# Attention output: division after a round trip through memory, in place of PE transposes

## The edit

Before, each group's raw outputs (`o_raw`) are transposed on PE, divided on DVE by token, and when all four groups are there, transposed back (`onT`). After, each group's `o_raw` is written to `o_scratch` in DRAM; once all four are there, one load brings the outputs into a channel-by-token tile `oC` and one brings the sums, each repeated for 8 channels, into `sumC`. DVE takes the reciprocal of the whole 128 x 512 tile (`inv`, unit 7 of the next body), GpSimd multiplies, and the product with `w_out` moves from unit 5 to unit 9. SyncE's order changes with it.

```diff
 PLAN = {
-    1: [("o3", "prev"), None, ("q", "next")],
+    1: [None, None, ("q", "next")],
-    4: [("onT", "prev"), None, None],
-    5: [("out", "prev"), ("o0", "this"), None],
-    7: [None, ("kf", "next"), None],
+    7: [("inv", "prev"), ("kf", "next"), None],
-    9: [("o1", "this"), None, None],
+    9: [("out", "prev"), None, None],
-    13: [("o2", "this"), None, None],
 }
+            def write_o(g, b):
+                sp.wait_ge(o_raw_ready, 4 * b + g + 1)
...
+                sp.dma_start(o_scratch[P * g:P * (g + 1)], o_raw[:, :]).then_inc(o_written, 16)
+            def load_o(b):
+                sp.wait_ge(o_written, 64 * (b + 1))
...
+                raw = o_scratch.rearrange("(h w) t -> h w t", w=VW)
+                sp.dma_start(oC[:, :], raw[:, 0:HD, :]).then_inc(o_loaded, 16)
+                sp.dma_start(sumC[:, :], raw[:, HD:HD + 1, :].to_broadcast([H, HD, T])).then_inc(o_loaded, 16)
 # SyncE, a middle body
+                    write_o(3, b - 1)
                 load_m(1, b)
                 for n in range(2):
                     sp.wait_ge(parts_ready[n], b + 2)
                     write_scratch(n)
-                    store(b - 1)
+                    if n == 0 and kind != "first":
+                        load_o(b - 1)
+                load_m(2, b)
                 for n in range(2):
                     sp.wait_ge(scratch_written[n], 16 * NPROD * (b + 2))
                 slab(0, b + 1)
-                load_m(2, b)
+                write_o(0, b)
+                    store(b - 1)
                 slab(1, b + 1)
+                write_o(1, b)
                 load_m(3, b)
                 slab(2, b + 1)
+                write_o(2, b)
                 load_m(0, b + 1)
                 slab(3, b + 1)
 # DVE
+                elif name == "inv":
+                    dve.wait_ge(o_loaded, 32 * (b + 1))
+                    nc.vector.reciprocal(invC[:, :], sumC[:, :]).then_inc(inv_ready, 1)
 # GpSimd, between split(1, b + 1) and place_v(0, b + 1); hand_over(b) moves behind square(b + 1)
+            def normalise_o(b):
+                pool.wait_ge(inv_ready, b + 1)
+                nc.gpsimd.tensor_tensor(oT[:, :], oC[:, :], invC[:, :], ALU.mult).then_inc(oT_ready, 1)
 # after the last body
-            for name in ("o3", "onT", "out"):
-                use(name, B - 1)
+            use("out", B - 1)
```

More of the change, by code:

```diff
@@ L79, in rows_of, with build @@
     return slice(first, first + count)
-def build(nc, x, weights, cols, rows, rel_in, k_rel, ident, out, scratch, rel_scratch):
+def build(nc, x, weights, cols, rows, rel_in, k_rel, ident, out, scratch, rel_scratch, o_scratch):
     fp32, fp32r, i32 = mybir.dt.float32, mybir.dt.float32r, mybir.dt.int32
@@ L129, in build @@
         o_raw = sb("o_raw", [P, T])
-        rsum = sb("rsum", [P, 2, TB, 4])
-        o_n = sb("o_n", [P, TB, C])
+        oC = sb("oC", [P, T])
+        sumC = sb("sumC", [P, T])
+        invC = sb("invC", [P, T])
         oT = sb("oT", [P, T])
@@ L153, in build @@
         sh_tok = sh_ps[:, :].rearrange("p (j c) -> p j c", j=TB)
-        sh_heads = sh_ps[:, :].rearrange("p (j h w) -> p j h w", j=TB, w=VW)
         sh_m = sh_ps[0:16, 0:P]
@@ L191, in build @@
         m_made = sem("m_made")
-        o_made = sem("o_made")
-        onT_made = sem("onT_made")
         out_made = sem("out_made")
@@ L231, in build @@
         o_raw_ready = sem("o_raw_ready")
-        rsum_ready = sem("rsum_ready")
-        o_n_ready = sem("o_n_ready")
+        o_written = sem("o_written")
+        o_loaded = sem("o_loaded")
+        inv_ready = sem("inv_ready")
         oT_ready = sem("oT_ready")
@@ L308, in slab @@
                 load_slab(g)
+            def write_o(g, b):
+                sp.wait_ge(o_raw_ready, 4 * b + g + 1)
+                settle(sp)
+                if g == 0 and positive(b):
+                    sp.wait_ge(o_loaded, 32 * b)
+                    settle(sp)
+                sp.dma_start(o_scratch[P * g:P * (g + 1)], o_raw[:, :]).then_inc(o_written, 16)
+            def load_o(b):
+                sp.wait_ge(o_written, 64 * (b + 1))
+                settle(sp)
+                if positive(b):
+                    sp.wait_ge(oT_ready, b)
+                    settle(sp)
+                raw = o_scratch.rearrange("(h w) t -> h w t", w=VW)
+                sp.dma_start(oC[:, :], raw[:, 0:HD, :]).then_inc(o_loaded, 16)
+                sp.dma_start(sumC[:, :], raw[:, HD:HD + 1, :].to_broadcast([H, HD, T])).then_inc(o_loaded, 16)
             def store(b):
@@ L369, in body @@
             def body(kind, b):
+                if kind != "first":
+                    write_o(3, b - 1)
                 load_m(1, b)
                 if kind == "last":
+                    load_o(b - 1)
+                    load_m(2, b)
+                    write_o(0, b)
                     store(b - 1)
-                    load_m(2, b)
+                    write_o(1, b)
                     load_m(3, b)
+                    write_o(2, b)
                     return
@@ L383, in body @@
                     write_scratch(n)
-                if kind != "first":
-                    store(b - 1)
+                    if n == 0 and kind != "first":
+                        load_o(b - 1)
+                load_m(2, b)
                 for n in range(2):
@@ L397, in _ @@
             bodies(sp, body)
+            write_o(3, B - 1)
+            load_o(B - 1)
             store(B - 1)
@@ L412, in take_bank @@
                         done, count = m_low, 4 * of + int(before[1]) + 1
-                    elif before[0] == "o" and before[1].isdigit():
-                        done, count = o_n_ready, 4 * of + int(before[1]) + 1
                     elif before in ("q", "k"):
@@ L419, in take_bank @@
                         done = {"xnT": xnT_ready, "xaT": xaT_ready, "v": v_staged, "r": th_ready, "kf": relu_ready,
-                                "kv": kv_read, "onT": oT_ready, "out": y_ready}[before]
+                                "kv": kv_read, "out": y_ready}[before]
                     pe.wait_ge(done, count)
@@ L442, in use @@
             def use(name, b):
+                if name == "inv":
+                    return
                 take_bank(name, b)
@@ L468, in use @@
                     nc.tensor.transpose(sh_m, negmax[:, g % 2, :], idf[:, :]).then_inc(m_made, 1)
-                elif name == "onT":
-                    pe.wait_ge(o_n_ready, 4 * (b + 1))
-                    transposes(o_n[:, :, :].rearrange(flat), onT_made)
                 elif name == "out":
@@ L474, in use @@
                     by_token(oT, W_O, out_made)
-                else:
-                    pe.wait_ge(o_raw_ready, 4 * b + int(name[1]) + 1)
-                    transposes(o_raw, o_made)
             def max_tile_of(tile, b):
@@ L590, in read_av @@
                 if positive(n):
-                    act.wait_ge(o_made, n)
+                    act.wait_ge(o_written, 16 * n)
                 nc.scalar.copy(o_raw[:, :], av_ps[:, :]).then_inc(o_raw_ready, 1)
@@ L637, in read_out @@
                     ins, done = nc.scalar.copy(kv_sb[:, :, :], sh_tok), kv_read
[L638 to L642, removed]
                 elif name[0] == "m":
@@ L676, in _ @@
             read_av(STEPS - 1, B - 1)
-            read_out("onT", B - 1)
         @block.vector
@@ L755, in read_out @@
                     return
[L756 to L767, removed]
+                elif name == "inv":
+                    dve.wait_ge(o_loaded, 32 * (b + 1))
+                    if positive(b):
+                        dve.wait_ge(oT_ready, b)
+                    nc.vector.reciprocal(invC[:, :], sumC[:, :]).then_inc(inv_ready, 1)
             dve.wait_ge(x_first_loaded, 16)
@@ L815, in _ @@
             bodies(dve, body)
-            read_out("o3", B - 1)
+            read_out("inv", B - 1)
             read_out("out", B - 1)
@@ L919, in residual @@
                 nc.gpsimd.tensor_tensor(res_next[:, :, :], ffn[:, :, :], xb[:, :, :], ALU.add).then_inc(res_next_ready, 1)
+            def normalise_o(b):
+                pool.wait_ge(inv_ready, b + 1)
+                if positive(b):
+                    pool.wait_ge(out_made, b)
+                nc.gpsimd.tensor_tensor(oT[:, :], oC[:, :], invC[:, :], ALU.mult).then_inc(oT_ready, 1)
             def hand_over(b):
@@ L965, in body @@
                     split(1, b + 1)
-                hand_over(b)
+                if kind != "first":
+                    normalise_o(b - 1)
                 if kind != "last":
@@ L970, in body @@
                     square(b + 1)
+                hand_over(b)
+                if kind != "last":
                     x_and_bias(b + 1)
@@ L977, in _ @@
             bodies(pool, body)
+            normalise_o(B - 1)
 def kernel(L0_attn_x, L0_attn_ln_g, L0_attn_ln_b, L0_attn_w_qkv, L0_attn_b_qkv, L0_attn_w_rel, L0_attn_w_out,
@@ L1024 @@
     rel_scratch = nc.dram_tensor("rel_scratch", (NPROD * C, T), mybir.dt.float32, kind="Internal").ap()
```

(3 more changed lines are left out.)

## The program it belongs to

```python
xn = layernorm(x)
q, k, v = heads(layernorm(xn) * g + b) @ w_qkv + b_qkv
attn = softmax(q @ k.T * hd**-0.5 + rel_bias)     # per head, 512 x 512
o = attn @ v                                      # per head, 512 x 8
a = concat_heads(o) @ w_out + b_out
f = sigmoid(xr @ W_r.T) * (square(relu(xk @ W_k.T)) @ W_v.T)   # xr, xk: mixes of xn and xn shifted by a token
out = x + a + f
```

## Baseline

| what | value |
|---|---|
| time, 3 runs | median 494.6 us (491.32 to 495.07) |
| profiled execution | 494.74 us, span 493.0 us |
| busy over the span | PE 438.0, VectorE (DVE) 364.6, ScalarE (ACT) 334.3, GpSimd (POOL) 169.6 us |
| a stretch of 55.40 us in the middle | PE busy 53.08, DVE 45.13, ACT 43.18, POOL 21.95 us; 63 GB/s |
| chain that ended last | PE 68%, DVE 12%, DMA 6%; the transposes' line, L428, 5% |
| first matmul for batch 7's `xaT` (unit 0), for its gate `r` (unit 6), for its V (unit 8) | 381.8, 403.6, 411.0 us (the last of each set) |
| store of 256 KB, from issue to landing | median 4.6 us, shortest 2.2 us |

### Profiler output for the unedited kernel

One profiled execution on the slowest core, in us unless ns is written; L12 is line 12 of the kernel. 1 busy time (PEld: TensorE's weight loads), 2 busy tenths in 40 slices (PEclk: granted clock), 3 DMA queues, 4 the chain that ended last, 5 costly groups with the idle time before them and its releaser, 6 DMA issues.

```text
span 493.0 us, 9653 instructions
## 1 busy us (share of the span) xinstructions
PE 438.0 (89%) x2620; PEld 186.2 (38%) x2620; DVE 364.6 (74%) x714; ACT 334.3 (68%) x651; POOL 169.6 (34%) x284
## 2 busy tenths in 40 slices
PE   5752799999999999999999999999999999999984
PEld 3421433433443334433443444333443344333322
DVE  5943568787778877897779777887789778898701
ACT  2200267777777876788777877787678877777781
POOL 3540352354415360536235441536053623300000
PEclk9999999999999999999999999999999999999996
DMA  7444204111331114111411133011411141110000
GB/s 203 138 117 141 87 4 133 60 35 33 105 114 34 35 39 145 33 33 33 149 65 33 33 103 113 33 33 42 142 33 33 33 154 60 33 34 23 3 2 21
DMA packets 21092, 33.28 MB, mean 68 GB/s; under 512 B 2665, under 2 KB 10089, under 8 KB 21075
## 3 DMA queue, kind: packets, MB, share of 16 engines
q1 hardware_dynamic: 21075, 33.07, 21.7%
HBM read 15.83 MB, written 15.47 MB: 63 GB/s over the span
## 4 chain that ended last, share of the span: by engine, by line
PE 68%; DVE 12%; DMA 6%; SPq 5%; issue 4%; ACT 2%; POOL 1%; DVEq 0%; ACTq 0%; POOLq 0%
PE av_ps L525 23%; PE max_ps L499 22%; DVE negmax L736 11%; PE sh_ps L433 7%; PE sh_ps L428 5%; PE sh_ps L438 5%; PE sc_ps L513 4%; DMA scratch<-parts_k 3%; SPq L352 2%; SPq L276 1%; PE sh_ps L468 1%; ACT probs L583 1%; DMA rel_scratch<-rel_parts 1%; SPq L335 1%; DMA K<-scratch 1%
## 5 line engine op out<-in xcount | busy, mean ns | idle before, releaser
L736 DVE TENSOR_REDUCE negmax<-max_ps 128x1 f32<-128x512 f32 x512 | 324.7, 683 | 92.0 <-PE max_ps L499 90.5
L583 ACT ACTIVATE probs<-sc_ps 128x512 f32<-128x512 f32 x512 | 273.4, 603 | 63.3 <-PE sc_ps L513 61.5
L499 PE MATMUL max_ps<-K,Q 48*128 48x512 f32 x512 | 198.3, 469 | 28.2 <-DMA K<-scratch 11.2
L513 PE MATMUL sc_ps<-Q,K 50*128 50x512 f32 x512 | 193.9, 456 | 2.6 <-ACT probs L583 1.8
L499 PEld LDWEIGHTS max_ps<-K,Q 48*128 48x128 f32 x512 | 87.0, 190 | 158.5 <-DVE negmax L736 122.7
L525 PE MATMUL av_ps<-probs,V 128*32 128x512 f32 x1024 | 137.2, 608 | 2.9 <-ACT probs L583 2.9
L513 PEld LDWEIGHTS sc_ps<-Q,K 50*128 50x128 f32 x512 | 84.0, 185 | 13.9 <-ACT probs L583 8.9
L865 POOL TENSOR_TENSOR V<-v_stage,row_sb 128x32 f32<-128x32 f32 x128 | 28.2, 252 | 155.6 <-ACT v_stage L632 78.2
L649 ACT CAST nm_rows<-sh_ps 16x128 fp32r<-16x128 f32 x32 | 8.1, 252 | 39.2 <-PE sh_ps L468 39.2
L525 PEld LDWEIGHTS av_ps<-probs,V 128*32 128x32 f32 x1024 | 20.2, 108 | 36.6 <-ACT probs L583 30.7
L592 ACT COPY o_raw<-av_ps 128x512 f32<-128x512 f32 x32 | 18.8, 588 | 6.3 <-PE av_ps L525 5.5
(11 more groups left out here) (74 smaller groups left out, 327.2 us busy)
## 6 DMA issues: line engine op xcount, KB each, us to landing
scratch<-parts_q SPq DMA_DIRECT2D x24, 256.0 KB
scratch<-parts_k SPq DMA_DIRECT2D x24, 256.0 KB
Q<-scratch SPq DMA_DIRECT2D x62, 96.0 KB
K<-scratch SPq DMA_DIRECT2D x62, 96.0 KB
out<-y_sb SPq DMA_DIRECT2D x8, 256.0 KB, 4.6
Q<-nm_rows SPq DMA_DIRECT2D x64, 8.0 KB
x_all<-x SPq DMA_DIRECT2D x1, 768.0 KB, 7.9
rel_scratch<-rel_parts SPq DMA_DIRECT2D x3, 256.0 KB
```

Source lines behind the costliest of these rows:

```text
L499: nc.tensor.matmul(max_ps[:, bank(tile), :], Q[part, head // 2, i * P:(i + 1) * P], K[part, head // 2, :], start=True, stop=True).then_inc ...
L513: nc.tensor.matmul(sc_ps[:, bank(4 * s + i), :], K[part, head // 2, kt * P:(kt + 1) * P], Q[part, head // 2, :], start=True, stop=True).th ...
L583: nc.scalar.activation(probs[:, (4 * s + i) % RING, :], sc_ps[:, bank(4 * s + i), :], ACT.Exp, scale=SCALE).then_inc(probs_ready, 1)
L736: nc.vector.tensor_reduce(negmax[:, g % 2, col:col + 1], max_ps[:, bank(tile), :], AX.X, ALU.max, negate=True).then_inc(rows_maxed, 1)
```

## On the chip

Change in run time: +5.3%.

| | before | after |
|---|---|---|
| median, us | 493.8 (491.32 to 495.07) | 520.19 (517.07 to 520.97) |
| ratio, 95% interval | | 1.0529 [1.0467, 1.0591] |
| span of the profiled execution, us | 493.0 | 518.8 |
| mean granted PE clock, share of 2.4 GHz | 0.991 | 0.907 |

The change costs 5.3%; the forecast was a gain. The page of the changed kernel: busy time by engine, then busy tenths and granted clock in 40 slices, then the group of the new reciprocal (busy us, mean ns, idle before it); the last line is the clock of the kernel before.

A forecast was written before the change was run, and what follows sets the result against it. PE, busy 53.08 of 55.40 us, was taken to bound the middle of a batch. A net gain of 2 us a batch, about 16 over eight, and 9 lost at the end gave 494.6 - 16 + 9, near 488 us (478 to 499).

The forecast's parts named there:

- the block: On DVE: one added reciprocal over 512 columns, at 6 to 8 ns a column, 3 to 4.4 us in one piece.
- the price of what is removed: Mid-batch: five transpose sets, 2.95 us, plus four reciprocal and multiplication pairs on DVE; gain 3.6 us a batch.
- its standing: Behind the reciprocal PE still has about 3.6 us of work, so it stalls for 1 to 2 us.
- The loads: Issued near 289 us behind 768 KB of writes, landing near 296, just before the reciprocal's place near 297.
- The feared way to slower: Loads 3 us late every batch, DVE and PE standing: loss of 1 us a batch, with the end about 508 us.
- The end: Last copy to store: 7 us before, about 16 after with the round trip lying bare; 9 us lost.

## Review

### Why the prediction was wrong

**The main cause.** The change puts a reciprocal of 128 x 512, 3.33 us in one piece, on VectorE between the short reductions that free PE's three banks for the maxima. With 16 of the 512 columns and everything else kept, the changed kernel took 488.53 us instead of 520.19; with that one instruction added to the kernel before, it took 525.21 instead of 494.0 (the kernel before, timed beside it). Shown from both sides, the block costs 31 to 32 us, more than the whole loss of 26. The 488.53 us lie on the forecast of 488 by chance: the forecast had the block in it, and a much larger gain.

**The step that failed first: the price of what is removed.** The prediction held that PE bounds, being busy 53.08 of 55.40 us, so that what it does less counts at nearly full weight, and put five sets of transposes and four small divisions at 3.6 us a batch, 29 in all. Taking all of them out of the kernel before, with nothing in their place, shortened a body (the loop of one batch, 16 units of four maxima each) by about 0.8 us, and the kernel from 494.0 to 490.39. In the changed kernel with the short reciprocal a body is 1.4 us shorter (51.99 against 53.35 on average). In the first of the two, PE's busy time fell from 51.1 to 48.7 us a body, and over the span the time that PE stands before a maximum until VectorE has freed a bank rose from 9.5 to 20.8 us: much of the removed work lay where PE would otherwise have waited. VectorE's timeline in the changed kernel shows that pace in plain units:

```profile
297.30 2.48 DVE L751 TENSOR_REDUCE negmax<-max_ps 128x1 f32<-128x512 f32 x4 [0.30 <-PE max_ps L521]
300.08 2.68 DVE L751 TENSOR_REDUCE negmax<-max_ps 128x1 f32<-128x512 f32 x4 [0.30 <-PE max_ps L521]
```

Four reductions take 2.48 us and the gap between two units is 0.30, together 2.78; units whose reductions follow without a gap take 2.50. The unit that had the transposes back took 2.90 with them and 2.78 without. A busy share of 96% did not show that so little would be won. The chain of waits showed 0.59 us for a set, which is its length on the path, not what is won when it goes.

**The block was sized right, its standing partly by luck.** Forecast 3 to 4.4 us, measured 3.33. PE was to stand 1 to 2 us, and stands 1.97; but 3 to 4.4 us less the 3.6 us of work that PE was held to have left gives at most 0.8. At the block that starts at 305.70 PE had 2.0 us of work left, until 307.66, and the bank came free only when the first reduction behind the block had ended, near 309.6. A body without a fall of the clock is 2.3 us longer than with the short reciprocal (54.27 against 51.99). The loads were to land just before the reciprocal's place; in the loop they landed 3.2 us before it or earlier (at 302.40 for the one at 305.70), and it waited for none. The feared way to slower, loads that come late, did not happen; the 508 us given for it are not the sum of its own terms either, 494.6 + 8 + 9 = 512.

**The step that was missing: PE's clock.** The forecast had no term for it. After five of the seven blocks the granted clock fell from 2.4 to 1.2 GHz, for 3.4 to 10.2 us. Four of the bodies 1 to 6 had a fall and took 55.8 to 58.9 us against 54.27 of the two without, 10.7 us in sum. With the block cut in four the longest stand for VectorE was 0.9 us, and no fall was left in these bodies of the one execution traced; so there the falls hang on the standing in one piece. A stand that long is not the only thing that a fall follows: in its last body that execution had one of 50 us after two stands of 0.90 us, and the kernel without the division one of 26 us after none above 0.5 us in the 20 us before it. What brings these is open.

The Trainium skill, in "TensorE: Matmul & The Clock Gate", section "HAM oscillation — how this bites in real kernels", describes kernels whose waits bring the clock down over and over, and reckons the loss as half of the time spent at the lower clock. By that rule the 23.9 us of low clock in bodies 1 to 6 would cost 11.9 us, an estimate; the trace has 10.7, so it agrees within about a tenth.

**The end.** The prediction gave 9 us; it is 7.8, from 6.44 to 14.26 us between last copy and last store. With the short reciprocal it is 11.2 (483.52 - 472.27), so 3 us of the 7.8 are the reciprocal and 4.8 the trip through memory, net of the transposes and the division that it replaces.

**The sum, from the spans, by the forecast's terms.** 493.0 before. The work removed: 3.0 us gained up to the start of body 1 (1.1 with the short reciprocal, so that the rest is not shown to be the work), 8.1 in bodies 1 to 6 and 2.4 in body 7, 13.5 in all where 29 were forecast. The block, without the clock: 13.7 in bodies 1 to 6 and 2.9 in unit 7 of body 7, 16.6 where some 13 were forecast (3.6 less 2 us a batch). The clock: 10.7 in bodies 1 to 6, and an estimated 4.2 in body 7, which is what remains there, 14.9 where none was forecast. The end: 7.9 up to the end of the span, where 9 were forecast. That is 493.0 - 13.5 + 16.6 + 14.9 + 7.9 = 518.9, against a span of 518.8.

### What to carry to other kernels

When one engine hands short work to another through a few buffers, ask whose time sets a plain stretch: read the length of such a stretch against each engine's sum in it, not the busy share over the span. An instruction several times as long as the ones that pace a loop holds the other engine up for its length, and that of the next short one, less what the other engine still has to do. If that engine is PE, the clock can come on top: here 2.3 us a body for the block, and 1.8 on average for the falls. Before removing work that looks costly on PE, look whether units with and without it differ in length.

### What the runs showed of the hardware

- VectorE's reciprocal in memory on chip took 230 ns for 16 columns, 938 for 128 and 3,330 for 512, which is 6.25 ns for each further column ((3,330 - 230) / 496); a reduction over 512 columns, read from PSUM, takes 681 ns altogether. The Trainium skill, in "VectorE: DVE Perf Modes", section "First, the fixed hardware budget", says that the reciprocal is an iterative division that repeats. No run here shows the repeats; the trace shows only that a column costs several times what it costs in the reduction.
- PE's granted clock fell after four of six standings of 1.97 us in the changed kernel and after the one of 2.48, for different lengths after the same standing (3.4 to 10.2 us). What decides which was not tried.
- A load of 256 KB from `o_scratch` landed in 3.3 us at the shortest and 4.7 at the median for the outputs; the sums, each row read eight times and issued right behind the outputs on the same queue, took 6.5 at the median. What the repeated reading itself costs was not separated.
